# Ternary weights as sign times size, the bf16 sums formed by TensorE identity products

### What does this kernel compute?

```python
def ternary_quant(w_fp32, g=64):
    w = w_fp32.astype(jnp.bfloat16)
    w_g = w.reshape(-1, g)
    scale = jnp.clip(jnp.mean(jnp.abs(w_g), axis=-1, keepdims=True), 1e-08, None)
    q = jnp.clip(jnp.round(w_g / scale), -1, 1)
    w_hat = (q * scale).reshape(w.shape)
    return w + jax.lax.stop_gradient(w_hat - w)      # two bf16 roundings
...
gu = jnp.einsum('bsd,hd->bsh', x, ternary_quant(w_gate_up))
gate, up = jnp.split(gu, 2, axis=-1)
hn = rms_norm(jax.nn.silu(gate) * up)
return jnp.einsum('bsh,dh->bsd', hn, ternary_quant(w_proj))
```

### What was edited?

The weights' value is built as sign times size. For each chunk TensorE forms scale minus size by two products with a plus and a minus identity, ScalarE rounds that to bf16 (`wstep`), TensorE forms size plus step by two more products, VectorE multiplies this sum, read from PSUM, by the mask (`wbig`), and GpSimd multiplies by the sign into `wq`. Three PSUM banks serve these products in turn. The conversion of the weight to bf16 on ScalarE, one or two of GpSimd's products, the subtraction and the addition are gone.

```diff
@@ -116,7 +116,6 @@
          ("back_x", 1), ("weights", 8), ("back_x", 2), ("back_x", 3), ("weights", 9), ("back_b", 0), ("weights", 10),
          ("decays", 0), ("weights", 11), ("decays", 1)]
 WF_IN = "wf_even_in", "wf_odd_in"
-POOL_DIFF = 4
 WEIGHTS_AHEAD = 2
 assert [k for part, k in START if part == "weights"] == list(range(NQ))
 DT_STEPS = 12
@@ -184,6 +183,8 @@
         wo = sb("wo", [P, DIN // P, DM])
         wq = sb("wq", [P, NQ, 512], BF16)
         groups = sb("groups", [P, P], BF16)
+        plus = sb("plus", [P, P], BF16)
+        minus = sb("minus", [P, P], BF16)
         cst = sb("cst", [P, N_CONST])
         convw = sb("convw", [P, NCH, TAPS])
         convb = sb("convb", [P, NCH])
@@ -251,12 +252,14 @@
         wabs, wbig, wsign = (
             vt[:, 1].rearrange("p a c -> p (a c)")[:, QR * 256 * n:QR * 256 * (n + 1)].bitcast(BF16)
             .rearrange("p (b c) -> p b c", c=512) for n in range(3))
+        wstep = y[:].rearrange("p a c -> p (a c)").bitcast(BF16).rearrange("p (b c) -> p b c", c=512)
+        QB = SCAN + [MB]
         dden = dneg
         fout = sb("fout", [P, 2, DM])
 
         names = """x0_in xr_in wi_in wo_in wf_even_in wf_odd_in small_in ident_in const_in
             groups_set mhalf_set aexp aneg_set wo_scaled
-            q_abs q_sign q_sum q_scale q_big q_size q_hat q_diff q_done
+            signs_set q_abs q_sign q_sum q_scale q_big q_gap q_step q_join q_size q_done
             ln_stats ln_step ln_vareps ln_rstd ln_xn
             xnT_ps xnT_sb xhi_sb xlo_sb
             dt_ps dt_raw dt_neg dt_exp dt_step
@@ -600,11 +603,28 @@
                         mamba_down(t - 1)
                     side(b, i, 4)
 
+            def group_sums(c):
+                pe.wait_ge(s["q_abs"], c + 1)
+                if c >= 3:
+                    pe.wait_ge(s["q_size"], c - 2)
+                mm(QB[c % 3][:], groups[:], wabs[:, c % QR, :], start=True, stop=True).then_inc(s["q_sum"], 1)
+
+            def scale_gap(c):
+                pe.wait_ge(s["q_scale"], c + 1)
+                mm(QB[c % 3][:], plus[:], wscale[:, c % QR, :], start=True, stop=False)
+                mm(QB[c % 3][:], minus[:], wabs[:, c % QR, :], start=False, stop=True).then_inc(s["q_gap"], 1)
+
+            def size_sum(c):
+                pe.wait_ge(s["q_step"], c + 1)
+                mm(QB[c % 3][:], plus[:], wabs[:, c % QR, :], start=True, stop=False)
+                mm(QB[c % 3][:], plus[:], wstep[:, c % QR, :], start=False, stop=True).then_inc(s["q_join"], 1)
+
             def weights(c):
-                pe.wait_ge(s["q_abs"], c + 1)
+                group_sums(c)
+                if c >= 1:
+                    scale_gap(c - 1)
                 if c >= 2:
-                    pe.wait_ge(s["q_scale"], c - 1)
-                mm(SCAN[c % 2][:], groups[:], wabs[:, c % QR, :], start=True, stop=True).then_inc(s["q_sum"], 1)
+                    size_sum(c - 2)
 
             pe.wait_ge(s["ident_in"], 16)
             for part, k in START:
@@ -620,6 +640,8 @@
                 elif part == "weights":
                     if k == 0:
                         pe.wait_ge(s["groups_set"], 3)
+                        pe.wait_ge(s["signs_set"], 2)
+                        pe.wait_ge(s["dt_raw"], 1)
                     weights(k)
                 elif part == "conv":
                     if k == 0:
@@ -643,6 +665,9 @@
                         pe.wait_ge(s["dt_step"], DT_STEPS)
                         pe.wait_ge(s["const_in"], 16)
                     exponents(0, DECAYS[k])
+            scale_gap(NQ - 1)
+            size_sum(NQ - 2)
+            size_sum(NQ - 1)
             pe.wait_ge(s["q_done"], NQ)
             pe.wait_ge(s["wo_scaled"], DIN // P)
             for b in range(BATCH):
@@ -800,12 +825,18 @@
                 if c % 2 == 0:
                     act.wait_ge(s[WF_IN[c // 2 % 2]], c // 4 * 16 + 16)
                 if c >= QR:
-                    act.wait_ge(s["q_big"], c - QR + 1)
-                    act.wait_ge(s["q_hat"], c - QR + 1)
-                nc.scalar.activation(wq[:, c, :], wstage[:, c % QR, :], ACT.Copy)
+                    act.wait_ge(s["q_join"], c - QR + 1)
+                    act.wait_ge(s["q_done"], c - QR + 1)
                 run(wabs[:, c % QR, :], wstage[:, c % QR, :], ACT.Abs, "q_abs")
                 run(wsign[:, c % QR, :], wstage[:, c % QR, :], ACT.Sign, "q_sign")
 
+            def weight_step(c):
+                act.wait_ge(s["q_gap"], c + 1)
+                run(wstep[:, c % QR, :], QB[c % 3][:], ACT.Copy, "q_step")
+
+            act.wait_ge(s["ident_in"], 16)
+            run(plus[:], ident, ACT.Copy, "signs_set")
+            run(minus[:], ident, ACT.Copy, "signs_set", scale=-1.0)
             for part, k in START:
                 if part == "turn_x":
                     front_a(0)
@@ -817,8 +848,11 @@
                         weights(c)
                 elif part == "gate":
                     front_gate(0, k, bank[k % 2])
-                elif part == "weights" and k + WEIGHTS_AHEAD < NQ:
-                    weights(k + WEIGHTS_AHEAD)
+                elif part == "weights":
+                    if k >= 1:
+                        weight_step(k - 1)
+                    if k + WEIGHTS_AHEAD < NQ:
+                        weights(k + WEIGHTS_AHEAD)
                 elif part == "conv":
                     taps(0, k, bank[k % 2])
                     if k > 0:
@@ -833,6 +867,7 @@
                     back_b(0)
                 elif part == "decays":
                     exponents(0, DECAYS[k])
+            weight_step(NQ - 1)
             act.wait_ge(s["wo_in"], 16)
             for c in range(DIN // P):
                 run(wo[:, c, :], wo[:, c, :], ACT.Copy, "wo_scaled", scale=normw[:, c:c + 1])
@@ -906,15 +941,9 @@
             front_a(0)
             for part, k in START:
                 if part == "weights":
-                    j = k % QR
-                    pool.wait_ge(s["q_big"], k + 1)
-                    tt(wbig[:, j, :], wbig[:, j, :], wscale[:, j, :], ALU.mult).then_inc(s["q_size"], 1)
                     pool.wait_ge(s["q_size"], k + 1)
                     pool.wait_ge(s["q_sign"], k + 1)
-                    tt(wbig[:, j, :], wbig[:, j, :], wsign[:, j, :], ALU.mult).then_inc(s["q_hat"], 1)
-                    if k < POOL_DIFF:
-                        pool.wait_ge(s["q_hat"], k + 1)
-                        tt(wbig[:, j, :], wbig[:, j, :], wq[:, k, :], ALU.subtract).then_inc(s["q_diff"], 1)
+                    tt(wq[:, k, :], wbig[:, k % QR, :], wsign[:, k % QR, :], ALU.mult).then_inc(s["q_done"], 1)
             pool.wait_ge(s["xr_in"], 16)
             for b in range(BATCH):
                 sequence(b)
@@ -1141,18 +1170,16 @@
                 dve.wait_ge(s["q_sum"], c + 1)
                 if c >= QR:
                     dve.wait_ge(s["q_done"], c - QR + 1)
-                v.tensor_scalar(wscale[:, j, :], SCAN[c % 2][:], 1.0 / GROUP, 1e-8, ALU.mult, ALU.max)\
+                v.tensor_scalar(wscale[:, j, :], QB[c % 3][:], 1.0 / GROUP, 1e-8, ALU.mult, ALU.max)\
                     .then_inc(s["q_scale"], 1)
                 dve.wait_ge(s["q_scale"], c + 1)
                 stt(wbig[:, j, :], wscale[:, j, :], above, wabs[:, j, :], ALU.mult, ALU.is_lt).then_inc(s["q_big"], 1)
 
-            def weight_values(c):
+            def weight_sizes(c):
                 j = c % QR
-                if c >= POOL_DIFF:
-                    dve.wait_ge(s["q_hat"], c + 1)
-                    v.tensor_tensor(wbig[:, j, :], wbig[:, j, :], wq[:, c, :], ALU.subtract).then_inc(s["q_diff"], 1)
-                dve.wait_ge(s["q_diff"], c + 1)
-                v.tensor_tensor(wq[:, c, :], wq[:, c, :], wbig[:, j, :], ALU.add).then_inc(s["q_done"], 1)
+                dve.wait_ge(s["q_big"], c + 1)
+                dve.wait_ge(s["q_join"], c + 1)
+                v.tensor_tensor(wbig[:, j, :], wbig[:, j, :], QB[c % 3][:], ALU.mult).then_inc(s["q_size"], 1)
 
             v.memset(groups[:], 0.0).then_inc(s["groups_set"], 1)
             dve.wait_ge(s["groups_set"], 1)
@@ -1178,7 +1205,7 @@
                 elif part == "weights":
                     weight_scales(k)
                     if k >= 2:
-                        weight_values(k - 2)
+                        weight_sizes(k - 2)
                 elif part == "conv":
                     conv_taps(0, k, bank[k % 2])
                 elif part == "back_x" and k == 3:
@@ -1186,8 +1213,8 @@
                     skip(0, 0)
             dve.wait_ge(s["const_in"], 16)
             dve.wait_ge(s["xr_in"], 16)
-            weight_values(NQ - 2)
-            weight_values(NQ - 1)
+            for c in range(NQ - 2, NQ):
+                weight_sizes(c)
             pre(0, 0)
             mask(0, 0, range(2))
             dve.wait_ge(s["q_done"], NQ)
```

### What does the profiler show before the change?

How to read it: one execution, slowest core, us unless ns; L and a number is a source line. 1 busy time by engine, 2 the same in 40 slices (tenths; PEclk the granted TensorE clock), 3 DMA queues, 4 the chain that set the end, 5 groups by cost and what they waited for, 6 DMA issues and landing times.

```text
span 444.7 us, 4929 instructions
## 1 busy us (share of the span) xinstructions
PE 364.5 (82%) x1491; PEld 210.7 (47%) x1508; DVE 311.2 (70%) x552; ACT 226.3 (51%) x415; POOL 171.3 (39%) x173
## 2 busy tenths in 40 slices
PE   1977372586898989897998898997989899999984
PEld 1532150262554456564454556554454566556553
DVE  3579999727779676548696873849797746768542
ACT  1686683154352466656252748554334857443442
POOL 1067566205206152242507061605243334375542
PEclk9996887959999999999999999999999999999999
DMA  7422713310222313141414133231414032433400
GB/s 210 173 87 53 231 52 119 122 62 1 90 89 74 117 41 123 39 138 42 142 46 131 59 93 97 75 116 43 128 61 129 32 122 98 128 123 130 127 35 24
DMA packets 22394, 42.25 MB, mean 95 GB/s; under 512 B 4192, under 2 KB 8928, under 8 KB 22240
## 3 DMA queue, kind: packets, MB, share of 16 engines
q1 hardware_dynamic: 22368, 41.94, 29.3%
HBM read 34.59 MB, written 7.34 MB: 94 GB/s over the span
## 4 chain that ended last, share of the span: by engine, by line
PE 39%; DVE 30%; issue 9%; ACT 8%; DMA 6%; SPq 5%; POOL 1%; POOLq 0%; DVEq 0%; ACTq 0%
PE bank L465 10%; PE bank L396 7%; SPq L349 5%; PE bank L445 5%; DVE ca L1003 5%; DMA vt<-scr 4%; PE bank L430 3%; DVE bank L1048 3%; DVE vt L1043 3%; PE bank L383 2%; PE bank L390 2%; PE bank L492 2%; DVE vt L1147 2%; DMA scr<-home 2%; DVE hh L1067 2%
## 5 line engine op out<-in xcount | busy, mean ns | idle before, releaser
L465 PE MATMUL bank<-vt 128*128 128x512 f32 x160 | 81.9, 610 | 16.4 <-DVE bank L1048 8.3
L1003 DVE SCALAR_TENSOR_TENSOR ca<-bank,convw,ca 128x511 f32<-128x511 f32 (+2 forms) x72 | 53.8, 748 | 22.9 <-ACT ca L661 20.9
L661 ACT ACTIVATE tf<-bank 128x512 f32<-128x512 f32 x32 | 19.1, 598 | 79.1 <-PE bank L445 79.1
L1048 DVE TENSOR_TENSOR bank<-bank,expo 128x512 f32<-128x512 f32 x60 | 41.6, 694 | 23.3 <-PE bank L465 23.3
L864 POOL TENSOR_TENSOR vt<-vt,expo 128x512 f32<-128x512 f32 x48 | 51.4, 1093 | 8.2 <-DMA vt<-scr 8.2
L396 PE MATMUL bank<-xnT,wi 128*128 128x512 f32 x96 | 48.0, 624 | 5.3 <-DVE ca L1003 4.8
L881 POOL TENSOR_TENSOR xall<-xall,fout 128x256 f32<-128x256 f32 x16 | 16.5, 1033 | 92.0 <-DVE fout L1078 92.0
L445 PE MATMUL bank<-wq,xhi 128*128 128x512 bf16 x113 | 36.2, 392 | 17.5 <-DVE wq L1155 8.6
L853 POOL TENSOR_TENSOR hr<-hv,mhalf 128x1 f32<-128x1 f32 x16 | 8.6, 540 | 107.8 <-ACT hv L661 107.8
L465 PEld LDWEIGHTS bank<-vt 128*128 128x128 f32 x160 | 27.7, 189 | 39.6 <-issue 24.3
L445 PE MATMUL bank<-wq,xlo 128*128 128x512 bf16 x128 | 39.7, 393 | 0.0
(11 more groups left out here) (101 smaller groups left out, 712.3 us busy)
## 6 DMA issues: line engine op xcount, KB each, us to landing
scr<-home SPq DMA_DIRECT2D x16, 320.0 KB, 2.2
vt<-scr SPq DMA_DIRECT2D x16, 250.0 KB
vt<-scr SPq DMA_DIRECT2D x16, 220.0 KB
vt<-scr SPq DMA_DIRECT2D x32, 100.0 KB
vt<-scr SPq DMA_DIRECT2D x16, 200.0 KB
hh<-in_wf SPq DMA_DIRECT2D x6, 512.0 KB, 3.9
vt<-scr SPq DMA_DIRECT2D x16, 187.5 KB
vt<-scr SPq DMA_DIRECT2D x32, 75.0 KB
```

Source lines behind the costliest of these rows:

```text
L465: last = mm(SCAN[i % 2][:], vt[:, i % 2, k, DIN:VCOLS], vt[:, i % 2, k, 0:DIN], start=i == 0 and k == 0, stop=k != 3, skip_group_check=True)
L661: nc.scalar.activation(out_ap, in_ap, func, **kw).then_inc(s[name], 1)
L1003: stt(ca[:, c % 2, sh:SEQ], src[:, 0:SEQ - sh], convw[:, c, tap:tap + 1], ca[:, c % 2, sh:SEQ], ALU.mult, ALU.add).then_inc(s[name], 1)
L1048: v.tensor_tensor(acc, acc, decay((b % 2) * TPB + i, E_SCALE + k), ALU.mult).then_inc(s["scaled"], 1)
```

### How long did it take before?

| what | value |
|---|---|
| median of 3 runs | 447.13 us (446.01 to 448.2) |
| the profiled execution: its own time, its span | 446.47 us, 444.7 us |
| VectorE busy in the span | 311.2 us (70%) |
| TensorE matmul busy in the span | 364.5 us (82%) |
| 20 to 56 us: busy VectorE, ScalarE, TensorE, GpSimd | 32.55, 25.99, 23.34, 22.07 us of 36.00 |
| 56 to 75.2 us: the same | 18.82, 12.02, 8.23, 13.15 us of 19.20 |
| 75.2 to 444 us: the same | 251.25, 181.94, 323.68, 134.76 us of 368.80 |
| VectorE L1003, the three taps of a convolution block | 72 operations, mean 748 ns |

### What was predicted before the run?

The prediction took VectorE to set the pace until the first product with the weights, and a ring of waits to do so after the change. Sum: 447.1 + 16.8 + 5.5 - 2 = 467 us, range 457 to 476 us.

### Did it help?

Run time went up by 4.4%.

The changed kernel takes 467.18 us (median of 4, 465.93 to 468.32) against 447.59 us before on the same chip (446.01 to 448.2). The ratio is 1.0443 with a 95% interval of 1.0403 to 1.0483: 4.4% slower.

What follows compares the result with a forecast made beforehand.

Steps and rivals of the forecast that it cites:

- the ring: Five start-phase rounds: VectorE, GpSimd and ScalarE wait on each other in turn, 7.7 us a round against 4.37, +16.8 us.
- The pace before: Start phase, until the first product with the weights at 75.28 us: VectorE sets the pace, busy 32.55 of 36.00 us.
- handing over: In each of the five rounds: some 0.25 us for passing work between engines, part of the 7.7 us.
- TensorE's products are off the path: Start phase: TensorE's added products are short and off the path; no time was added for them in the rounds.
- The trade on VectorE: Start phase: subtraction and addition leave VectorE, 15.2 us; twelve products reading PSUM come, about 0.68 us each, 8.2 us.
- The forecast's rival: Start phase: ScalarE's wait does not hold up the convolution; VectorE sheds 7.0 us and more, about 439 us; chance faster 0.06.
- The stretch behind the rounds: After the five rounds, up to the first product with the weights, 21.1 us before: +5.5 us.
- the wait of the skip coefficient: Behind the five rounds: the skip coefficient waits in the same way as the rounds do, about 2.5 us.
- the last chunk's chain: Behind the rounds: last chunk needs TensorE, ScalarE, VectorE, GpSimd in turn behind the decays' exponentials, about 3 us.
- The step that failed: At the scan's start: some 2 us come back, as its first masks and transfers are ready when the weights are.

### Why was the prediction right, and where its terms were off?

The main cause: the change lets ScalarE prepare chunk k+2 only when chunk k-2 is wholly finished, and VectorE finishes its part of that chunk only in its turn at chunk k, just ahead of the convolution block whose first step stands behind that preparation on ScalarE. This closes a ring over VectorE, GpSimd, ScalarE and VectorE. With two more sign buffers, and nothing else of the change undone, the kernel took 446.84 us in place of 467.18, no longer measurably different from the 446.81 us of the kernel before on that chip (ratio 0.998, 0.9943 to 1.0017). The forecast named this ring and its size; its hit to the microsecond is luck, since the terms beside the ring missed and their misses cancelled.

**The pace before.** The forecast said that VectorE sets the pace in the start phase. It was busy 21.24 of 21.80 us in the five rounds of one chunk and one convolution block.

**The ring.** Forecast 7.7 us a round against 4.37 and +16.8 us in five (the terms give 3.33 us a round more, not the 3.35 that it used); measured 7.42 us and +15.3 us (37.12 against 21.86). Its parts came out as summed: VectorE's three operations 0.68, 0.69 and 0.68, GpSimd 1.15, ScalarE's size and sign 1.15, the first step 0.76, three taps 2.32. These add up to 7.43 us, so what the hand-overs take is given back where operations of one engine overlap; the forecast's 0.25 us for handing over was its excess. Three runs stand behind the mechanism. Two more sign buffers brought the round to 4.15 us. With the buffers as they are but ScalarE's first step of the convolution put ahead of the chunk's preparation, four of the five rounds also took 4.15 us, and the kernel 454.13 us. And the wait for the finished chunk, put alone into the old kernel, lengthened its five rounds by 11.9 us and took it to 465.2 us.

**TensorE's products are off the path.** That is what the forecast said, and it was true in the five rounds: with all of the added products issued twice these took 37.11 against 37.12 us. Behind the rounds, where the forecast had them only in the chain of the last chunk, doubling them cost 4.1 us. And with ScalarE's first step put ahead, one round in five took 5.74 us, because that step waited 1.85 us for TensorE's convolution products.

**The trade on VectorE.** Forecast 15.2 us off, for the subtraction and the addition, and 8.2 us on, for the size product. Measured: twelve size products of 682 ns, 8.2 us; and the mask operation fell from 890 to 693 ns, another 2.4 us. The forecast's rival gave the mask operation some time back as a wait for GpSimd; the trace has only 0.4 us of idle time before it, and the gain is in its busy time. The rival forecast said that without the hold-up the kernel would end at about 439 us. With the ring opened by the two buffers its weights are ready 3.5 us sooner than before (71.75 against 75.28 us), not 7. In the five rounds it gains only 1.1 us (20.74 against 21.86): in four of them the addition that left VectorE took 0.41 us and the size product that came takes 0.68, the fifth gains the 1.0 us that these four lose (a subtraction of 0.42 us and an addition of 1.26 left), and what remains is the gain of the mask operation. Most of the subtractions and long additions (1.26 us) left VectorE behind the rounds, where it now waits some 3 us for TensorE's sums of the last chunks. Another 1.3 us come ahead of the rounds and 1.1 behind them. The stretch after the first product is 1.1 us longer (370.5 against 369.4). That leaves the profiled execution 2.4 us shorter than that of the kernel before, which is within the spread of either kernel's executions; the medians of the whole are equal.

**The stretch behind the rounds,** up to the first product with the weights. Forecast +5.5 us, measured +3.6 (24.70 against 21.13). With two more sign buffers it takes 20.05 us, so the same wait accounts for 4.65 us of it. The forecast added what the wait of the skip coefficient and the last chunk's chain cost there (2.5 and 3 us) and took nothing off for VectorE's work that is gone.

**The step that failed.** "Some 2 us come back, since the scan's first masks and transfers are then ready when the weights are." They did not: from the first product with the weights to the end it took 372.0 us against 369.4, 2.6 us more. The transfers were indeed ready: before the change GpSimd waited for them twice in this place (1.94 and 1.49 us), after it no longer. VectorE began the scan's first work 2.1 us before that product, against 0.1 us before the change, but did it beside GpSimd's sign products and scalings, and took longer. Its two scan products and the product for `home` in the kernel before:

```profile
75.74 1.28 DVE L1037 TENSOR_TENSOR vt<-vt,expo 128x512 f32<-128x512 f32 x2
...
78.17 0.68 DVE L1013 TENSOR_TENSOR home<-xnat,dt_all 128x512 f32<-128x512 f32 x1
```

The timeline of the changed kernel:

```profile
91.86 3.11 DVE L1066 TENSOR_TENSOR vt<-vt,expo 128x512 f32<-128x512 f32 x2
...
92.92 4.21 POOL L899 TENSOR_TENSOR vt<-vt,expo 128x512 f32<-128x512 f32 x3
...
96.11 1.56 DVE L1042 TENSOR_TENSOR home<-xnat,dt_all 128x512 f32<-128x512 f32 x1
...
97.60 0.67 DVE L1096 TENSOR_TENSOR hh<-tf,bank 128x512 f32<-128x512 f32 x1
```

Its two scan products took 3.11 us, against 1.28 before, and the product for `home` 1.56 against 0.68, so that its first feed-forward product began 4.59 us after TensorE's first weights product, against 4.24. The larger part is TensorE's clock. Two windows of the kernel before, and the same two of the changed kernel, hold TensorE's first and its second gate and up products (start and end us, length, busy of TensorE, its weight loads, VectorE, ScalarE and GpSimd, granted clock, DMA share, GB/s):

```profile
75.28:79.00 3.72, 3.72 (x11) 1.70 (x12) 3.56 (x5) 0.11 (x1) 1.53 (x1) 0.54 0.27 100
80.26:82.30 2.04, 2.03 (x9) 1.08 (x10) 1.34 (x4) 0.10 (x1) 1.29 (x2) 1.00 0.41 161
```

```profile
93.00:95.00 2.00, 1.99 (x10) 1.08 (x10) 2.00 (x3) 0.05 (x1) 2.00 (x2) 1.00 0.00 0
98.30:102.00 3.70, 3.67 (x9) 1.58 (x10) 1.06 (x4) 0.07 (x1) 0.31 (x1) 0.54 0.45 150
```

Before, the first ran at a granted clock of 0.54 (nearly all at 1.2 GHz) and the second at the full 2.4 GHz; after, it is the other way round. The low clock costs little on the first, since VectorE is busy with the scan (before the change it waited 0.68 us for their result), and its whole length on the second: ScalarE got their result 8.92 us after the first weights product against 6.92 before. That is 2.0 of the 2.6 us, 0.3 of it from the later start of the second products (5.32 against 4.99 us) and 1.7 from the clock. The lag stays: ScalarE's same step is 1.9 to 2.2 us late in every later tile until 330 us after the first weights product, and the rest of the 2.6 us comes in the last tiles. With two more sign buffers, the same program from that product on, the second products began equally late (5.32 us) but ran at full speed (0.60 us a pair), the result came after 7.25 us, and the stretch took 370.5 us; so it did with ScalarE's first step put ahead. The 1.1 us that remain there against the kernel before were not followed. Before the change TensorE had been idle for 8.57 us ahead of its first weights product, after it for 2.81 us; no run here shows what decides at which level the second products run. All this is read from one trace of each kernel, and 13 executions of the kernel before alone range from 444.82 to 449.67 us.

**The sum.** Forecast 467, measured 467.18. That is closer than its terms deserve: the rounds and the stretch behind them were forecast 3.4 us too long (1.5 and 1.9), the start of the phase was left out (1.1 us shorter; that ScalarE no longer converts the weights is the likely reason, but no run tests it), and the 2 us that were to come back were 2.6 us of loss. +16.8 + 5.5 - 2.0 was forecast and -1.1 + 15.3 + 3.6 + 2.6 measured, both 20.3 or 20.4 us. What the forecast got right on its merits is the ring and its size.

**The order on ScalarE, and the repeated gap.** In the changed kernel ScalarE's first step of the convolution starts at 43.01 us, behind a wait that it has no part in. The page "PSUM — Partial Sum Buffer" of the Trainium skill, section "Engine vs sequencer instructions", says that the queues of ScalarE, VectorE and GpSimd are strictly first in, first out; the trace agrees. The gap ahead of VectorE's taps was 3.17 to 3.20 us in round after round, and two more buffers closed it. The page "Perfetto Trace Analysis" of the Trainium skill, section "Optimization Strategy", says that the same gap repeated on an engine that should be full can mean too few buffers; the trace agrees here too.

### What carries over to other kernels?

When a change frees a buffer later than before, look at what stands behind the wait for it in the waiting engine's order, and follow it back to the engine that frees it: if it arrives there, the round costs the sum of the whole ring (7.42 us here, of which VectorE, the busiest engine, works 4.13), however much busy time the change removes. Such a ring is opened by more buffers of that one tensor (two of 1 KB in each partition, taken from a tensor that is idle then: 446.84 us) or, in part, by putting the work that others wait for ahead of the wait (454.13 us, where the last chunks were left as they were). Sum it up from single durations before building; an engine's busy total (VectorE's fell by 5 us here, while the kernel became 4.4% slower) says nothing about it.

### What did the runs show of the hardware?

- VectorE's bf16 addition of two SBUF operands of 128x512 takes 0.42 us when it starts while GpSimd is idle, and 1.26 us when it starts beside a GpSimd product (the busy time of the row grows, not an idle time); the product that reads one operand from PSUM in f32 took 0.68 us on average over twelve chunks. "VectorE: DVE Perf Modes" of the Trainium skill, section "Why PSUM operands drop a tier", says that an fp32 operand in PSUM holds an operation at the 1x rate; 0.68 against 0.42 us agrees with it.
- VectorE's f32 product with two SBUF operands took 0.68 us as a rule and up to 1.64 us beside GpSimd's work.
- Whether TensorE's second gate and up products fell on the 1.2 or the 2.4 GHz level (0.54 or 1.00 granted) moved their result by 1.7 us (8.92 against 7.25 us after the first weights product, in the changed kernel and in the one with two more sign buffers), with no difference in the program there. The stretch from that product to the end took 372.0 and 370.5 us. The mean granted clock of the start phase's stretches ahead was 0.78 to 0.82 before the change and 0.81 after it; with two more buffers it was 1.00.
